# Rope attention with keys projected into columns, values for two groups in one job, and an early start of the next part

**Profile.** The page is one execution under the profiler, slowest core; times in us unless marked ns, Lnnn a source line. Parts: engine busy times, 40 slices in busy tenths (PEclk is TensorE's granted clock), DMA queues, the critical chain, the costliest instruction groups (busy, mean ns, idle before and its releaser), DMA issues.

```text
span 1543.0 us, 28746 instructions
## 1 busy us (share of the span) xinstructions
PE 1480.2 (96%) x11536; PEld 1270.6 (82%) x11536; DVE 957.3 (62%) x1989; ACT 592.0 (38%) x1428; POOL 565.0 (37%) x468
## 2 busy tenths in 40 slices
PE   6899999999999998999899999999999999999986
PEld 5788888888888876887788899888889988888973
DVE  7656666665656667666866556455655645565588
ACT  4312132222213214442355353444435344444556
POOL 4535364444436314652134122222312222231258
PEclk9999999999999999999899999999999999999998
DMA  6101020111102003220102011110201101020201
GB/s 196 42 29 48 22 69 23 47 29 42 42 28 63 7 21 96 62 76 21 42 28 70 1 42 28 28 42 14 57 1 42 29 28 42 8 61 3 79 6 55
DMA packets 84302, 64.45 MB, mean 42 GB/s; under 512 B 7280, under 2 KB 71024, under 8 KB 84176
## 3 DMA queue, kind: packets, MB, share of 16 engines
q1 hardware_dynamic: 83600, 62.47, 14.1%
q10 hardware_dynamic: 576, 0.20, 0.1%
HBM read 60.56 MB, written 2.10 MB: 41 GB/s over the span
## 4 chain that ended last, share of the span: by engine, by line
PE 47%; DVE 2%; POOL 1%; issue 1%; ACT 0%; DVEq 0%; ACTq 0%; POOLq 0%
PE att_proj L70 35%; PE att_att L791 4%; PE att_sco L749 4%; PE att_att L766 2%; PE att_proj L713 1%; PE att_sco L728 1%; POOL ffn_y L471 0%; DVE ffn_top L423 0%; DVE ffn_y L465 0%; POOL x_rows L409 0%; DVE ffn_y L419 0%; PE att_att L237 0%; DVE stats L378 0%; DVE x_rows L1034 0%; ACT ffn_y L430 0%
## 5 line engine op out<-in xcount | busy, mean ns | idle before, releaser
L147 POOL TENSOR_TENSOR att_w_lo<-w_raw,att_w_hi 128x512 fp32r<-128x512 f32 x160 | 203.5, 1296 | 208.8 <-ACT att_w_hi L142 201.4
L1385 POOL TENSOR_TENSOR att_probs<-att_probs,att_total 128x512 f32<-128x512 f32 x64 | 82.8, 1294 | 461.0 <-DVE att_total L1018 344.6
L70 PE MATMUL att_proj<-att_w_hi,kv_hi 128*128 128x256 f32 x768 | 221.4, 288 | 11.0 <-DVE kv_lo L255 11.0
L70 PE MATMUL att_proj<-att_w_lo,kv_hi 128*128 128x256 f32 x768 | 216.7, 282 | 0.0
L70 PE MATMUL att_proj<-att_w_hi,kv_lo 128*128 128x256 f32 x768 | 216.5, 282 | 0.0
L70 PE MATMUL att_proj<-att_w_hi,att_o_hi 128*128 128x512 f32 x512 | 206.2, 403 | 5.1 <-issue 4.6
L70 PE MATMUL att_proj<-kv_hi,att_w_hi 128*128 128x512 f32 x512 | 208.3, 407 | 1.5 <-DVE kv_lo L246 1.5
L1034 DVE TENSOR_TENSOR x_rows<-att_proj,x_rows 128x512 f32<-128x512 f32 x128 | 88.4, 690 | 183.8 <-PE att_proj L70 183.8
L70 PE MATMUL att_proj<-kv_lo,att_w_hi 128*128 128x512 f32 x512 | 202.4, 395 | 0.0
L70 PE MATMUL att_proj<-kv_hi,att_w_lo 128*128 128x512 f32 x512 | 202.3, 395 | 0.0
L70 PE MATMUL att_proj<-att_w_lo,att_o_hi 128*128 128x512 f32 x512 | 201.0, 393 | 0.0
(11 more groups left out here) (166 smaller groups left out, 2854.6 us busy)
## 6 DMA issues: line engine op xcount, KB each, us to landing
w_raw<-in_wq SPq DMA_DIRECT2D x64, 256.0 KB, 3.0
w_raw<-in_wo SPq DMA_DIRECT2D x64, 256.0 KB, 2.8
w_raw<-in_wk SPq DMA_DIRECT2D x16, 256.0 KB, 3.1
w_raw<-in_wv SPq DMA_DIRECT2D x16, 256.0 KB, 3.4
w_raw<-in_gate_t SPq DMA_DIRECT2D x10, 256.0 KB, 2.9
w_raw<-in_up_t SPq DMA_DIRECT2D x10, 256.0 KB, 3.1
w_raw<-in_down_t SPq DMA_DIRECT2D x10, 256.0 KB, 3.0
spare<-in_ctx_t SPq DMA_DIRECT2D x4, 512.0 KB, 6.3
```

Source lines behind the costliest of these rows:

```text
L70: ins = eng.matmul(out, a, b, start=(first and n == 0), stop=(last and n == 3 * len(terms) - 1))
L147: eng.tensor_tensor(self.lo[:, chunk], self.raw[:, n % RAW_SLOTS], raw(self.hi[:, chunk]), ALU.subtract)\
L1385: eng.tensor_tensor(probs[:, u % 2, 0:n], probs[:, u % 2, 0:n], total[:, u % 2, 0:n].unsqueeze(2).broadcast_to([P, n, KL]), ALU.mult)\
```

**Old kernel.**

| what | us |
|---|---|
| median of 3 runs | 1547.54 (1547.27 to 1549.71) |
| the profiled execution's own time | 1544.8 |
| its span in the trace | 1543.0 |
| TensorE busy, whole span | 1480.2 (96%) |
| TensorE busy, 75 to 562 us (rope attention) | 483.79 of 487.00 |
| VectorE, ScalarE, GpSimd busy, 75 to 562 us | 306.02, 120.52, 214.15 |
| TensorE busy, 562 to 592 us (end of the attention, start of the feed-forward) | 20.87 of 30.00 |
| TensorE waits for GpSimd's normalised probabilities (L766), whole span | 9.2 in 9 waits, longest 3.4 |

**Task.**

```python
x = x + L0_xattn(layernorm(x), ctx_4096, ctx_4096, mask, wq, wk, wv, wo, 0)
    # q = rope(q @ wq): 32 heads of 128; k = rope(key @ wk), v = value @ wv: 8 heads of 128
    # softmax(q k^T / sqrt(128) + mask) v, then @ wo
x = x + L0_ffn(layernorm(x), w_gate, w_up, w_down)
    # inter = silu(gate) * up, floored to int8; 1376 wide; down, floored to int8
x = x + L1_xattn(x', ctx_4096, Wq, Wk, Wv, Wo, q_norm_w, k_norm_w)   # rms norms, no rope; x' = layernorm(x)
x = x + L1_ffn(...)                                                   # int8 fake-quant, gelu
```

**Modification.** In the rope attention, a K job now makes 128 columns of K^T for 512 keys (weights as the stationary side), VectorE multiplies it with the cosine and sine tables as it does with the queries, and GpSimd adds the two into `k_cols`; the transposes and their copy are gone. A V job makes V of two groups at once (chunks `C_V` and `C_V2`), copied by VectorE into a buffer of two generations; the jobs of the next pair of groups are spread over the key units, one each, and the last group's key units have none. `round_out` loses a wait. In the last two units the feed-forward's row tiles 0 to 3 are normalised, turned and split, and its first gate and up weights split, into memory that the attention has done with; statistics of rows 6 and 7 move into the feed-forward part, whose tiles 4 to 7 are turned behind the first half of its first chunk. Its flooring steps use fewer buffers.

```diff
+        self.turns = [(0, C_V), (1, C_V2), (0, C_K)] if pairs else [(0, C_K), (0, C_V)]
+        self.turns += [(0, C_Q + i) for i in range(GROUP)]
         for g in range(NKV):
             self.turns += [(g, C_O + i) for i in range(GROUP)]
             if g + 1 < NKV:
-                self.turns += [(g + 1, c) for c in (C_Q, C_Q + 1, C_K, C_V, C_Q + 2, C_Q + 3)]
+                self.turns += [(g + 1, c) for c in (C_Q, C_Q + 1, C_K)]
+                if not pairs:
+                    self.turns += [(g + 1, C_V)]
+                elif g % 2 == 0 and g + 2 < NKV:
+                    self.turns += [(g + 2, C_V), (g + 3, C_V2)]
+                self.turns += [(g + 1, c) for c in (C_Q + 2, C_Q + 3)]
...
         def keys(g, h):
-            return [("kv", g, h, j) for j in range(KVH)]
+            if not rope:
+                return [("kv", g, h, j) for j in range(KVH)]
+            if g % 2 == 0:
+                return [("k", g, h), ("v", g // 2, h, 1)]
+            return [("k", g, h)] + ([("v", (g + 1) // 2, h, 0)] if g + 1 < NKV else [])
 
         def outs(g, h):
             return [("out", g, h, t) for t in range(4)]
 
-        if g == 0 and n < 2:
+        if g == 0 and n == 0 and rope:
+            return [("v", 0, 1, 0)]
...
+            early = Intake(st, f"{tag}_early", 1, [st.spare[:, i] for i in range(4)], sco, (0, 1) * 4, dest=following.columns)
...
+            def k_job(g, h):
+                job = proj_job["k", g, h]
+                eng.wait_ge(w_split, weights.ready(g, C_K))
+                if g == 0:
+                    eng.wait_ge(intake.ctx_split[2 * h], 2)
+                    eng.wait_ge(intake.ctx_split[2 * h + 1], 2)
+                room(eng, job)
+                split_product(eng, proj[job % 4][:], [
+                    (heads(w_hi[:, C_K])[:, k], heads(w_lo[:, C_K])[:, k], ctx_cols(st.kv_hi, k, h), ctx_cols(st.kv_lo, k, h))
+                    for k in range(KT)]).then_inc(proj_full, 1)
+
+            def v_job(m, h, j):
+                job = proj_job["v", m, h, j]
+                eng.wait_ge(w_split, weights.ready(2 * m + 1, C_V2))
+                if m == 0:
+                    eng.wait_ge(intake.ctx_split[2 * h + j], 2)
+                room(eng, job)
+
+                def both(tile, k):
+                    return tile[:, C_V:C_V2 + 1:C_V2 - C_V, k * HD:(k + 1) * HD]
+
+                for i in range(2):
+                    keys = slice((tile_of(h, j) + i) * P, (tile_of(h, j) + i + 1) * P)
+                    last = split_product(eng, proj[job % 4][:, 2 * i * HD:2 * (i + 1) * HD], [
+                        (st.kv_hi[:, k, keys], st.kv_lo[:, k, keys], both(w_hi, k), both(w_lo, k))
+                        for k in range(KT)])
+                last.then_inc(proj_full, 1)
...
-                    if rope:
-                        eng.wait_ge(rotated, turn_job["kv", g, h, KVH - 1] + 1)
-                    else:
-                        eng.wait_ge(k_scaled, TKH * (2 * g + h) + i + 1)
+                    eng.wait_ge(k_scaled, TKH * (2 * g + h) + i + 1)
                     bank = key_bank(g, h, i)
                     for c in range(4):
                         last = eng.transpose(bank[:, c * P:(c + 1) * P], k_rows[:, 4 * i + c], st.ident[:])
...
             def scores(u):
                 g, h = u // 4, u % 4 // 2
                 if rope:
-                    eng.wait_ge(rotated, turn_job["q", u, 1] + 1)
+                    eng.wait_ge(rotated, max(turn_job["k", g, h], turn_job["q", u, 1]) + 1)
                 else:
                     eng.wait_ge(proj_drained, proj_job["q", u, 1] + 1)
-                eng.wait_ge(keys_copied, TKH * (2 * g + h + 1))
+                    eng.wait_ge(keys_copied, TKH * (2 * g + h + 1))
...
             if rope:
                 for j in range(KVH):
-                    kv_job(0, 0, j)
+                    v_job(0, 0, j)
+                k_job(0, 0)
                 eng.wait_ge(st.consts, 2)
                 for t in range(4):
                     intake.turn(eng, t)
                 q_job(0, 0)
                 q_job(0, 1)
-                turn_keys(0, 0)
                 q_job(1, 0)
...
+                turn(u + 1)
                 project(g, 1, 0, 0)
                 project(g, 1, 1, 0)
-                turn(u + 1)
+                weigh(u + 1)
                 project(g, 1, 2, 0)
-                weigh(u + 1)
                 project(g, 1, 3, 0)
-                for t in range(4):
-                    project(g, 1, t, 1)
+                project(g, 1, 0, 1)
+                eng.wait_ge(sco_drained, SJ * UNITS)
+                early.turn(eng, 0)
+                early.turn(eng, 1)
+                project(g, 1, 1, 1)
+                early.turn(eng, 2)
+                early.turn(eng, 3)
+                project(g, 1, 2, 1)
+                project(g, 1, 3, 1)
...
-            def rope_k(g, h, j):
-                what = "kv", g, h, j
-                job, r, half = proj_job[what], turn_job[what], HD // 2
-                bank = proj[job % 4][:].rearrange("p (b w d) -> p b w d", b=2, w=2)
-                a, b = (t[:, r % 2, 0:2 * HD].rearrange("p (b d) -> p b d", b=2) for t in (turn_a, turn_b))
-                eng.wait_ge(v_copied, KVH * (2 * g + h) + j + 1)
-                need(eng, rotated, r - 1)
-                eng.tensor_tensor(a, bank[:, :, 0], st.rope_cos_rows[:].unsqueeze(1).broadcast_to([P, 2, HD]), ALU.mult)
-                for src, dst in ((half, 0), (0, half)):
-                    sin = st.rope_sin_rows[:, dst:dst + half].unsqueeze(1).broadcast_to([P, 2, half])
-                    last = eng.tensor_tensor(b[:, :, dst:dst + half], bank[:, :, 0, src:src + half], sin, ALU.mult)
-                last.then_inc(proj_drained, 1)
-
-            def rope_q(u, i):
-                job, r = proj_job["q", u, i], turn_job["q", u, i]
+            def rope_turn(*what):
+                job, r = proj_job[what], turn_job[what]
                 bank = proj[job % 4][:].rearrange("p (b s) -> p b s", s=S)
                 a, b = (t[:, r % 2].rearrange("p (b s) -> p b s", s=S) for t in (turn_a, turn_b))
                 eng.wait_ge(proj_full, job + 1)
...
                     sin = st.rope_sin[src:src + 64].unsqueeze(1).broadcast_to([64, NBH, S])
                     last = eng.tensor_tensor(b[dst:dst + 64], bank[src:src + 64], sin, ALU.mult)
                 last.then_inc(proj_drained, 1)
+
+            def take_v(m, h, j):
+                job, pair = proj_job["v", m, h, j], tile_of(h, j)
+                eng.wait_ge(proj_full, job + 1)
+                eng.tensor_copy(v_rows[:, m % 2, pair:pair + 2],
+                                proj[job % 4][:].rearrange("p (b w d) -> p b w d", b=2, w=2)).then_inc(proj_drained, 1)
...
+                    elif row < EARLY_STATS:
...
+                add_up(u + 1)
+                out_low(u)
                 add_out(g, 0, 3)
-                out_low(u)
-                add_up(u + 1)
                 scale_rows(eng, st, chain, 1, 0)
                 out_low(u + 1)
-                for t in range(4):
-                    add_out(g, 1, t)
+                add_out(g, 1, 0)
+                early.lower_x(eng, 0)
+                early.lower_x(eng, 1)
+                add_out(g, 1, 1)
+                early.lower_x(eng, 2)
+                early.lower_x(eng, 3)
+                add_out(g, 1, 2)
+                add_out(g, 1, 3)
                 return
...
-                    if i == 0:
-                        g, h = u // 4, u % 4 // 2
-                        done = (g, 0) if h == 1 else (g - 1, 1)
-                        if done[0] >= 0:
-                            eng.wait_ge(proj_full, proj_job["out", *done, 3] + 1)
...
+                following.round_chunk(eng, 0, 0, 0, 0, P)
+                following.round_chunk(eng, 1, 0, 0, 0, P)
                 copy_turned(u + 1)
                 round_out(u + 1)
+                for t in range(4):
+                    early.normalise_late(eng, t)
+                for t in range(4):
+                    early.round_x(eng, t)
                 return
...
-                if what[0] == "kv":
-                    j = what[3]
-                    dst = k_rows[:, 2 * j:2 * j + 2].rearrange("p t d -> p (t d)")
-                    a, b = turn_a[:, r % 2, 0:2 * HD], turn_b[:, r % 2, 0:2 * HD]
+                a, b = (t[:, r % 2].rearrange("p (b s) -> p b s", s=S) for t in (turn_a, turn_b))
+                if what[0] == "k":
...
             for u in range(UNITS - 2):
                 g, n = divmod(u, 4)
-                work = [what for what in filling(g, n) if what[0] == "kv"]
-                for what in work[:-1]:
-                    rotate(*what)
+                for what in filling(g, n):
+                    if what[0] == "k":
+                        rotate(*what)
                 normalise(u)
-                for what in work[-1:]:
-                    rotate(*what)
                 if keys_after(u):
                     scale_keys(*keys_after(u))
```

(114 more changed lines are left out.)

117 lines of the change are left out of this document (63 added, 54 removed).

**Effect.** About level: a run takes 0.26% less time than it did.

The changed kernel takes 1544.32 us (median of 10 runs, 1541.92 to 1546.61) against 1548.32 us of the kernel before in the same rounds (10 runs, 1544.31 to 1550.96): ratio 0.9974, 95% interval 0.9964 to 0.9984, so 2.5 to 5.6 us less. The forecast was 1536, 12 us less. The profiled executions don't show the gain (spans 1543.9 us after and 1543.0 before): the one of before was among the fastest runs of its kernel, the one of after among the slower ones of its own. So the difference is followed by stages, and where stretches at the low clock blur it, over several traces.

The account below looks back on a forecast made before the run. TensorE was taken to bound the kernel. Of 8.5 us saved on transposes, 5 to 8 are given back and 1 to 3 stay; the seam adds 8 to 9, the start hardly moves: 1536 us, range 1526 to 1543.

Parts of the forecast that it names:

- the new projections: Rope attention: of 8.5 us saved by dropping the key transposes, 1 to 3 us were to stay.
- the projection gets no cheaper: Key/value units: 5.85 us of TensorE matmuls before; after, at most 2.9 us for K and 2.9 for V, the same.
- only the transposes go: Key units: turning keys back into columns disappears, 0.53 us each, 16 times, 8.5 us.
- paid back by K's rotation ahead of the normalisation: Key units: longer K rotation and addition delay the turn of the probabilities, giving back 5 to 8 us.
- half a microsecond in eight units and 2.5 in two: Turn some 0.5 us later in perhaps half of 16 units; last group's two, without V filler, may wait 2.5 us each.
- The start is VectorE's and hardly moves: Start of the attention: set by VectorE, its time about unchanged.
- The seam, 8 to 9 us: Attention to feed-forward: no rounding wait for a projection, four row tiles and first weights ready early; 8 to 9 us gained.
- The waits named in the forecast: Seam: TensorE's 2.7 us idle for ScalarE's rounding goes; 3.2 + 2.3 us of waits for normalised tiles shrink.
- row tiles 4 to 7 be ready 9 us after the start of the first chunk: Seam: about 9 us of statistics, scaling and turning against 5.5 us of matmuls; some 3 us of wait remain.

**Why the prediction was wrong.**

The direction was right and the size was not: forecast 12 us less, measured 4 (2.5 to 5.6). The main cause: the early start of the feed-forward part gave 5 to 6 us where 8 to 9 were forecast, and the new projections gave nothing where 1 to 3 were, because the start of the attention became 3.1 us longer. With the early start taken back, the kernel with the new projections alone took 1.0014 (1.0005 to 1.0023) of the time before. By stages, read as distances between starts of scores in the traces (means of two traces of before, and of three traces with this stage as the change has it; the seam's third trace of the old form is that with the early start taken back):

| stage | forecast, us | measured, us |
|---|---|---|
| start, to the scores of unit 2 | about 0 | 71.7 to 74.8: +3.1 |
| units 2 to 28 | with the next row | 461.6 to 458.0: -3.6 |
| unit 29, the last key unit | together -1 to -3 | 15.2 to 17.1: +1.9 |
| seam, last scores to the second attention's first | -8 to -9 | 237.2 to 232.2: -5.0 |
| sum | -9 to -12 | -3.6 |

- That the projection gets no cheaper and that only the transposes go, 0.53 us a key unit: right. The second key unit of a group went from 14.5 to 14.0 us.
- That most of this is paid back by K's rotation ahead of the normalisation: right in the mechanism, and in the net (-1.7 us over units 2 to 29) partly by luck. In the first key unit of a group GpSimd has the output weights to split, then K's addition, which grew from 0.73 to 1.29 us, then the normalisation that TensorE waits for. The unit grew from 15.15 to 15.27 us, although TensorE has less to do in it. From unit 2 on these waits grew by 9.4 us: by 0.65 in each of six such units, by 2.0 and 3.5 in the two last key units. The forecast gave back 5 to 8, and its own terms, half a microsecond in eight units and 2.5 in two, add up to 9. Against that stands what its sum left out: the two last key units lost a V job of 2.9 us each, and that work went to the time ahead of the first scores and to unit 1. With K's rotation moved behind the softmax on VectorE and GpSimd the first key unit takes 14.0 us, the waits fall from 17.1 to 6.5 us, and the kernel takes 0.9894 of the time before, 12 us less than the change as made. Which of the two queues gave how much was not tried. In one first key unit of the changed kernel the rows speak for GpSimd's: VectorE had inverted the row sums at 339.01 us, and GpSimd was free of the weights only at 339.71. In the two last key units either may decide.
- "The start is VectorE's and hardly moves": the step that failed. It was VectorE's, and for that reason it moved by 3.2 us to the first scores, all of which its rows show: the row tiles are normalised 0.9 us later, because TensorE puts the K job ahead of their turns; two V copies take 1.2; the K rotation takes 2.1 instead of 1.4; and the statistics and rotations behind it 0.4 more, in one small operation that took 0.95 us instead of 0.52, for a reason that stays open. The first scores start at 42.9 to 43.4 us instead of 39.5 to 39.7. With ScalarE copying V and the K job behind the turns, VectorE's last operation ahead of the first scores (the subtraction for row tiles 4 and 5) and the scores themselves both came 1.7 us earlier than with the change as made in one trace, and 0.6 in another. The forecast counted the added work in the middle, where VectorE has room, and not at the start, where it was busy 11.5 of 12 us from 24 to 36 us.
- The seam, 8 to 9 us: mis-sized, 5.0 by the traces and about 6 (4 to 8) by the times. The waits named in the forecast did go (2.7 us for ScalarE's rounding, 5.5 for normalised tiles), but of 10.5 us of waits between 545 and 620 us, 6.7 stand there after the change. The forecast let row tiles 4 to 7 be ready 9 us after the start of the first chunk, by statistics, scaling and turning. These took 7.7 us, but the rounding and the subtraction behind them, which it did not count, made it 12.2: the rounding stands in ScalarE's queue behind a table load of 1.28 us and three roundings of the next weights of about 2.0 us together. TensorE waited 4.5 us instead of some 3, and the granted clock from 592 to 602 us was 0.66. With the row tiles rounded first the wait was 2.6 us, and the seam 2.8 us shorter in one trace and 1.2 in another.
- TensorE loses more than the wait itself, which the forecast did not price: matmuls of 512 columns that start 0.23 us apart at a granted clock of 1.00 start 0.43 apart in the changed kernel behind its wait of 1.5 us at 25.6 us, where the granted clock was 0.50 until 31.3 us, which is 1.2 instead of 2.4 GHz. The Trainium skill, "TensorE: Matmul & The Clock Gate", Part 1, says that the number of matmuls at the low clock differs from run to run of one kernel. The two traces of before agree: from 48 to 60 us their granted clocks were 1.00 and 0.72, and they start unit 2 at 70.50 and 72.89 us with the same work.

**What to carry to other kernels.**

When work is moved to another engine, look at that engine's queue in every stage, not at its mean load: VectorE had a third of its time free and still set the start, and GpSimd, busy 36% of the span, still set the first key units. An operation whose result is needed later belongs behind one that the bottleneck engine waits for; here this order, changed in both queues at once, was worth three times the whole change. When work is spread anew over stages, ask of each stage what it gains and loses: here the last key units lost the work that had hidden their wait, and the start got it. And when tiles are meant to be ready behind some matmuls, follow them through each engine's program order to the last operation, where a weight rounding or a table load may stand first.

**What the runs showed of the hardware.**

Two traces of the same kernel differ by 2.4 us after 73 us of the span and by 5.6 us over all of it (1543.0 and 1548.6), which is more than the effect that was looked for: a pair of single traces could not have given its sign. The granted clock goes with such differences. From the first scores to those of unit 1 the traces of the changed projections took 15.6 us where the granted clock from 48 to 60 us was 1.00, 16.4 (two traces) where it was 0.86, and 17.4 to 17.5 (three) where it was 0.72.

ScalarE's table load at the seam of the changed kernel took 1.28 us (589.63 to 590.91). The Trainium skill, "ScalarE: Activation LUTs", section "What ACT_TABLE_LOAD costs", states about 1283 ns for the load and about 1380 more for a drain. The first agrees; of a drain the rows show nothing, as the operation before the load ends at 589.61 and the one behind it starts at 590.93.
